# A two-layer graph network: the edges of one node tile are gathered last

**Profiler page.** How to read it: one execution, slowest core, us unless ns; L and a number is a source line. 1 busy time by engine, 2 the same in 40 slices (tenths; PEclk the granted TensorE clock), 3 DMA queues, 4 the chain that set the end, 5 groups by cost and what they waited for, 6 DMA issues and landing times.

```text
span 2882.8 us, 50886 instructions
## 1 busy us (share of the span) xinstructions
PE 2423.4 (84%) x16874; PEld 2207.3 (77%) x16874; DVE 1301.3 (45%) x3284; ACT 1427.3 (50%) x3267; POOL 2105.9 (73%) x2184
## 2 busy tenths in 40 slices
PE   2789999999999986889998998776777778878888
PEld 1568889999999984678877887666666767777777
DVE  7876666666677634532344332111111133333332
ACT  6776655555444325654555544444444444444443
POOL 4577777777777676777777777777777777777774
PEclk8789999999999997999999999888898889989999
DMA  8334444444444446333333334333343444434442
GB/s 248 104 115 116 119 121 126 128 127 122 130 127 123 117 117 212 106 103 107 108 100 107 109 105 117 110 113 111 114 115 114 113 116 116 117 113 118 119 117 79
DMA packets 163609, 345.79 MB, mean 120 GB/s; under 512 B 40011, under 2 KB 93193, under 8 KB 163346
## 3 DMA queue, kind: packets, MB, share of 16 engines
q0 software_dynamic: 104064, 284.04, 34.5%
q1 hardware_dynamic: 58604, 56.08, 6.1%
q10 hardware_dynamic: 678, 2.40, 0.3%
HBM read 315.09 MB, written 27.27 MB: 119 GB/s over the span
## 4 chain that ended last, share of the span: by engine, by line
POOL 34%; PE 13%; issue 12%; DVE 2%; ACT 2%; DMA 1%; DVEq 1%; ACTq 0%
POOL rows L784 34%; PE psum L1797 4%; PE psum L1709 3%; PE psum L1836 3%; PE psum L1672 1%; DVE big L1336 1%; DMA rows<-h_rows,src_idx 1%; ACT big L979 1%; DVEq L1489 0%; ACT onehot L935 0%; DVE big L1498 0%; PE psum L1825 0%; PE psum L1755 0%; DMA rest_rows<-x 0%; ACT onehot L939 0%
## 5 line engine op out<-in xcount | busy, mean ns | idle before, releaser
L784 POOL DMA_INDIRECT rows<-h_rows,src_idx x2166 | 2074.3, 958 | 717.4 <-issue 649.7
L1797 PE MATMUL psum<-onehot,rows 128*128 128x128 f32 x5548 | 846.2, 306 | 295.8 <-DMA rows<-h_rows,src_idx 278.6
L1797 PEld LDWEIGHTS psum<-onehot,rows 128*128 128x128 f32 x5548 | 787.3, 218 | 350.8 <-DMA rows<-h_rows,src_idx 301.7
L1498 DVE TENSOR_TENSOR big<-big,psum 128x256 f32 x792 | 333.5, 421 | 778.1 <-PE psum L1797 652.5
L935 ACT ACTIVATE onehot<-iota_p,typed 128x128 f32<-128x128 f32 x1392 | 425.2, 388 | 469.9 <-PE psum L1797 469.6
L1728 PE MATMUL psum<-onehot,rows 128*128 128x80 f32 x3116 | 455.8, 271 | 25.9 <-DMA rows<-h_rows,src_idx 25.9
L1728 PEld LDWEIGHTS psum<-onehot,rows 128*128 128x128 f32 x3116 | 434.9, 197 | 46.6 <-DMA rows<-h_rows,src_idx 32.0
L1694 PE MATMUL psum<-big 128*128 128x128 f32 x2744 | 415.0, 280 | 8.5 <-DVE big L1319 8.4
L1694 PEld LDWEIGHTS psum<-big 128*128 128x128 f32 x2744 | 396.8, 195 | 22.9 <-DVE big L1319 9.6
L1836 PE MATMUL psum<-store,big 128*128 128x256 f32 x1568 | 346.4, 379 | 0.0
L1836 PEld LDWEIGHTS psum<-store,big 128*128 128x128 f32 x1568 | 297.9, 190 | 40.5
(11 more groups left out here) (174 smaller groups left out, 1559.2 us busy)
## 6 DMA issues: line engine op xcount, KB each, us to landing
rows<-h_rows,src_idx POOLq DMA_INDIRECT x2166
h_rows<-h SPq DMA_DIRECT2D x49, 128.0 KB
rest_rows<-x SPq DMA_DIRECT2D x49, 128.0 KB
w<-rest_rows SPq DMA_DIRECT2D x49, 128.0 KB, 3.0
rows<-in_x_dram SPq DMA_DIRECT2D x12, 512.0 KB, 9.2
h_rows<-big SPq DMA_DIRECT2D x12, 512.0 KB, 5.3
x_in<-in_x_dram SPq DMA_DIRECT2D x48, 128.0 KB
out_dram<-w SPq DMA_DIRECT2D x48, 128.0 KB
```

The source lines that it names most:

```text
L784: pool.indirect_dma_start(out=rows[:, b, k], out_offset=None, in_=table, in_offset=bass.IndirectOffsetOnAxis(ap=of[:, k:k + 1], axis=0),). ...
L1498: nc.vector.tensor_tensor(cols, cols, bank[bin_bank[n]][:, 0:C * P].rearrange("p (r w) -> p r w", r=C * R), ALU.add).then_inc(s_binned, 1)
L1797: mm = nc.tensor.matmul(bank[bin_bank[n]][:, c * P:(c + 1) * P], rows[:, b, k, c * P:(c + 1) * P], onehot[:, seq % 2, k], start=first_one, ...
```

**Old kernel.**

- median of 3 runs: 2882.96 us
- profiled execution: 2884.61 us, span 2882.8 us
- PE (TensorE matmul) busy: 2423.4 us, 84%
- POOL (GpSimd) busy: 2105.9 us, 73%
- ACT (ScalarE) / DVE (VectorE) busy: 1427.3 / 1301.3 us
- gathers, L784: 2166 of 958 ns
- idle before gathers: 717.4 us, of it "issue" 649.7, waiting for matmuls of L1728 (layer 0) 34.9, of L1797 (layer 1) 14.4
- chain that ended last: POOL L784 34%, PE 13%, issue 12%

**Computes.**

```python
# layer 0
h = relu(layernorm(x))
agg = segment_sum(h[src], dst, 6250)
x = x + relu(((1 + eps) * h + agg) @ W1 + b1) @ W2 + b2
# layer 1
h = relu(layernorm(x))
hx = einsum('ni,rio->rno', h, weight)            # 8 relations
agg = segment_sum(hx[edge_type, src], dst, 6250)
x = x + agg * 0.5**0.5 + h_bias + (h @ loop_weight) * 0.5**0.5
```

**Patch.** The gathered groups get a new order: the first two gathered groups of layer 0 (`ASIDE`), and the first four of layer 1 (`ASIDE1`), are gathered last. Their edges all go into one node tile (tile 12, `JOINT`, in layer 0; tile 0 in layer 1), and their sums are added to the hot sums of that tile and not to the ring. That tile is finished last, the others two or four groups earlier. In the last group of each layer every gather has a semaphore of its own, and TensorE multiplies tile by tile, the two column halves in different PSUM banks. Checks of the windows on which this rests are added to those that choose the slow path.

```diff
+    ASIDE, ASIDE1 = 2, 4
+    JOINT = int(node_at(HT)) // P
+    order0 = list(range(HG + ASIDE, NG)) + list(range(HG, HG + ASIDE))
...
+    order1 = list(range(HG1 + ASIDE1, NG)) + list(range(HG1, HG1 + ASIDE1))
...
+    def ring_ready(j):
+
+        for r in range(1, NR - ASIDE):
+            if node_at((HG + ASIDE + r) * KT) - DRIFT >= P * (j + 1):
+                return PRE + r
+        return PRE + NR - ASIDE
+
     def tail_ready(j):
-        for r in range(1, NR):
-            if node_at((HG + r) * KT) - DRIFT >= P * (j + 1):
-                return PRE + r
-        return PRE + NR
+        return PRE + NR if j == JOINT else ring_ready(j)
...
-    merges = {tail_ready(j): j for j in range(NT) if is_hot(j) and is_tail(j)}
+    merges = {ring_ready(JOINT): JOINT}
...
     def final_ready(j):
 
-        for r in range(1, NR1):
-            if node_at((HG1 + r) * KT) - DRIFT >= P * (j + 1):
+        for r in range(1, NR1 - ASIDE1):
+            if node_at((HG1 + ASIDE1 + r) * KT) - DRIFT >= P * (j + 1):
                 return r
-        return NR1
+        return NR1 - ASIDE1
 
     JOIN = final_ready(0)
     finals = {}
-    for r, j in sorted((max(final_ready(j), 0 if j else HOT1 + 2), j) for j in range(NT)):
+    for r, j in sorted((final_ready(j) if j else NR1, j) for j in range(NT)):
...
-                    ).then_inc(s_rows[b], 16)
+                    ).then_inc(s_last[k] if seq in (NR - 1, NR + NR1 - 1) else s_rows[b], 16)
...
-            for g in range(NR):
-                gather(g, HG + g, h0_rows, src_idx[:, HG + g])
+            for n, g in enumerate(order0):
+                gather(n, g, h0_rows, src_idx[:, g])
...
             def add_group(seq, zeroed):
-                at = dve.value_load(ring_i[0:1, HG + seq:HG + seq + 1], min_val=0, max_val=RING - 1)
+
+                aside = seq - (NR - ASIDE)
+                if aside < 0:
+                    at = dve.value_load(ring_i[0:1, order0[seq]:order0[seq] + 1], min_val=0, max_val=RING - 1)
+                else:
+                    at = dve.value_load(aside_i[0:1, aside:aside + 1], min_val=0, max_val=HOTW - W)
+                    dve.wait_ge(s_super, NSUP)
+                    dve.wait_ge(s_merge, len(merges))
...
-                cols = ring[:, :, bass.ds(at, W)]
+                cols = (ring if aside < 0 else hot)[:, :, bass.ds(at, W)]
+                if seq == NR - 1:
+                    nc.vector.tensor_tensor(cols[:, 0], cols[:, 0], bank[GATHER[seq % 2]][:, 0:W], ALU.add)
+                    nc.vector.tensor_tensor(cols[:, 1], cols[:, 1], bank[GATHER[(seq + 1) % 2]][:, W:C * W], ALU.add
+                                            ).then_inc(s_added, 1)
+                    return
...
                 for n in part:
                     c, k = divmod(n, tiles)
...
+                    if seq == NR - 1:
+                        k, c = divmod(n, C)
+                        if c == 0:
+                            pe.wait_ge(s_last[k], 16)
+                        elif k == 0:
+                            pe.wait_ge(s_added, seq)
...
-            def scatter_typed(g, q):
-
-                seq = NR + g - HG1
+            def scatter_typed(r, q):
+
+                seq = NR + r
                 b = seq % SLOTS
                 if q == 0:
-                    pe.wait_ge(s_rows[b], rows_count(seq))
-                    pe.wait_ge(s_typehot, g - HG1 + 1)
-                    if seq == NR:
+                    if r < NR1 - 1:
+                        pe.wait_ge(s_rows[b], rows_count(seq))
+                    pe.wait_ge(s_typehot, r + 1)
...
+                    if r == NR1 - 1 and c == 0:
+                        pe.wait_ge(s_last[k], 32)
+                        if n == LAST_BIN:
+                            pe.wait_ge(s_binned, n - 2)
+                    of = bank[LAST_BANKS[c] if n == LAST_BIN else bin_bank[n]]
```

More of the change, by code:

```diff
@@ L203, in hot_ready @@
                 return -(-(dense_at[i] + 1) // KT)
+    def ring_ready(j):
[3 more added lines that the diff above has]
+        return PRE + NR - ASIDE
     def tail_ready(j):
-        for r in range(1, NR):
-            if node_at((HG + r) * KT) - DRIFT >= P * (j + 1):
-                return PRE + r
-        return PRE + NR
+        return PRE + NR if j == JOINT else ring_ready(j)
     def is_hot(j):
-        return P * j < node_at(HT) + DRIFT + WB
+        return j <= JOINT
     def is_tail(j):
-        return P * (j + 1) > node_at(HT) - DRIFT
+        return j >= JOINT
     plan = {}
-    for ready, j in sorted((hot_ready(j) if is_hot(j) else tail_ready(j), j) for j in range(NT)):
+    for ready, j in sorted((tail_ready(j) if is_tail(j) else hot_ready(j), j) for j in range(NT)):
         r = ready
@@ L257, in gnn_program @@
     assert evacuated_by(clear_at[-1] + 2) < supers[0][1] and counted(LATE - 1) == HT
-    merges = {tail_ready(j): j for j in range(NT) if is_hot(j) and is_tail(j)}
+    merges = {ring_ready(JOINT): JOINT}
+    assert [j for j in range(NT) if is_hot(j) and is_tail(j)] == [JOINT]
     freed = [(r, j) for r in range(ROUNDS) for j in ((merges[r],) if r in merges else ()) + (
@@ L262, in gnn_program @@
     assert ring_tiles == sorted(ring_tiles) and HOTW >= P * (max(merges.values()) + 1)
-    assert len(merges) == sum(1 for j in range(NT) if is_hot(j) and is_tail(j))
     assert all(max(r, tail_ready(j)) == r for r, j in plan.items() if is_tail(j))
@@ L274, in gnn_program @@
     NTB = len(type_bins)
-    type_bins = [(a, z) for a, z in type_bins if a <= (NG - 1) * KT + WHOLE]
-    first_bin = [sum(1 for a, _ in type_bins if a < g * KT) for g in range(NG + 1)]
-    CALM = HG1 + HOT1 + 2
+    bin_at = {a: n for n, (a, _) in enumerate(type_bins)}
+    bins_of = [[b for b in type_bins if b[0] // KT == g and b[0] <= (NG - 1) * KT + WHOLE] for g in order1]
+    type_bins = [b for some in bins_of for b in some]
+    first_bin = [sum(len(some) for some in bins_of[:r]) for r in range(NR1 + 1)]
     bin_bank, bin_former = [], []
-    for n, (a, _) in enumerate(type_bins):
-        bin_bank.append(n % 2 if a < CALM * KT else n % 4)
+    for n in range(len(type_bins)):
+        bin_bank.append(n % 2 if n < first_bin[HOT1 + 2] else n % 4)
         bin_former.append(max((i for i in range(n) if bin_bank[i] == bin_bank[n]), default=None))
+    LAST_BIN = len(type_bins) - 1
+    LAST_BANKS = (bin_bank[LAST_BIN], (bin_bank[LAST_BIN] + 1) % 4)
+    assert first_bin[NR1 - 1] == LAST_BIN
     def bin_needs(n):
+        if n >= first_bin[NR1 - ASIDE1]:
+            return 0
         top = int(node_at(type_bins[n][0]) + DRIFT + WS - 1) // P
@@ L305, in gnn_program, with typed_part @@
     ROUNDS1 = max(finals) + 2
-    assert final_order[0] == 1 and sorted(final_order[k] for k in range(NT) if final_order[k]) == [
+    assert final_order[0] == 1 and final_order[-1] == 0 and finals[NR1] == 0 and sorted(final_order[k] for k in range(NT) if final_order[k]) == [
         j for j in final_order if j]
[L309 to L315, removed]
+    def typed_part(r, q):
+        g, every = order1[r], []
+        for n in range(first_bin[r], first_bin[r + 1]):
+            a, z = type_bins[n][0] - g * KT, min(type_bins[n][1] - g * KT, tiles_of(g))
+            some = [(n, c, k, k == a, k == z - 1) for c in range(C) for k in range(a, z)]
+            every += sorted(some, key=lambda mm: (mm[2], mm[1])) if r == NR1 - 1 else some
         return every[len(every) * q // KT:len(every) * (q + 1) // KT]
@@ L322, in bins_after @@
             return []
-        return [n for n, c, _, _, last_one in typed_part(HG1 + r, q) if c == C - 1 and last_one]
+        return [n for n, c, _, _, last_one in typed_part(r, q) if c == C - 1 and last_one]
     def tiles_of(g):
@@ L328, in group_of @@
     def group_of(seq):
-        return HG + seq if seq < NR else HG1 + seq - NR
+        return order0[seq] if seq < NR else order1[seq - NR]
     def rows_count(seq):
-        return 16 * sum(tiles_of(group_of(n)) for n in range(seq % SLOTS, seq + 1, SLOTS))
+        return 16 * sum(tiles_of(group_of(n)) for n in range(seq % SLOTS, seq + 1, SLOTS) if n != NR - 1)
     h0_rows = nc.dram_tensor("h0_rows", (NT * P, D), F32, kind="Internal").ap()
@@ L375, in gnn_program @@
         zero1 = sb("zero1", [P, 1])
-        check = sb("check", [P, 2, 12])
-        bound = sb("bound", [P, 2, 12])
-        broken = sb("broken", [P, 2, 12])
+        check = sb("check", [P, 2, 16])
+        bound = sb("bound", [P, 2, 16])
+        broken = sb("broken", [P, 2, 16])
         worst = sb("worst", [P, 2])
@@ L528, in gnn_program @@
         s_rows = [sem(f"s_rows{n}") for n in range(SLOTS)]
+        s_last = [sem(f"s_last{n}") for n in range(KT)]
         s_onehot = sem("s_onehot")
@@ L798, in _ @@
             pool.wait_ge(s_h1st, 16 * NT)
-            for g in range(HG1, NG):
-                gather(NR + g - HG1, g, h1_rows, src_idx[:, g])
+            for n, g in enumerate(order1):
+                gather(NR + n, g, h1_rows, src_idx[:, g])
```

(74 more changed lines are left out.)

44 lines of the change are left out of this document (25 added, 19 removed).

**After the run.** New time over old: 0.9973, so close to no change.

| | before | after |
|---|---|---|
| median of 12 runs | 2882.93 us | 2874.26 us |
| range | 2874.96 to 2886.64 | 2871.44 to 2875.66 |
| ratio, 95% interval | | 0.9973, 0.9965 to 0.9982 |
| span of the profiled execution | 2882.8 us | 2873.0 us |

The kernel became 8.7 us faster, where 20 were forecast. The page of the changed kernel, whole-kernel sums first, then the chain's shares and the gathers' row, looks like the one of before: the difference is in a few places.

What follows compares the result with a forecast made beforehand. Both ends of the gathering were taken as bound by what follows the last gather, not by the gathers. 9 us in layer 0 plus 13 at the end minus 2 for finals gave 20: 2863 us, 8 in 10 between 2852 and 2875.

Steps and rivals of the forecast that it cites:

- 9 in layer 0: End of layer 0: some 11 us sooner, less the cost of tile rounds moved ahead of the last gathers; counted as 9 us.
- The end of layer 1: After layer 1's last gather: only tile 0 left, not three products of node tiles; end at 2870 us, 13 us sooner.
- A price for finals that fall into layer 1's counting stretch: Layer 1: finals fall four groups earlier, where TensorE also counts; one more there may cost 2 to 3 us.
- When the last gather of layer 0 lands: End of layer 0: last gather issued at 1063.7 us, its rows there near 1067.5 us with a landing of 2.72 us.
- the prediction's strongest way to a slower kernel: Both layers: finals and rounds moved forward delay later gathers by 8 us several times; near 2895 us; slower 0.03.
- "About 2 us" from landing to the last aggregation: End of layer 0: after the rows land, two matmuls and two adds for the one waiting tile take about 2 us.
- 10 us from the last aggregation to layer 1's first gather: Between the layers: 10 us of chain after the last tile's aggregation, so layer 1 begins near 1080 us.

**Why the prediction was wrong.**

It forecast 20 us: 9 in layer 0, 13 at the end, less 2 for layer 1's finals. Measured were 8.7 us by the medians. In the traces (9.8 us) layer 1 begins 8.5 us later, its gathers take 3.8 us less, and the end is 14.5 us shorter.

- **The end of layer 1: right.** With one node tile left after the last gather, 13 us less were forecast; from the last gather's start to the end it took 16.1 us against 30.6. (The prediction's landing was read 0.95 us too late: the row's 2.72 us count from the start of the gather, not from its end.) With layer 1's part of the change alone the kernel took 2867.37 us against 2881.41, 14 us less. This is the main cause of the measured gain.
- **A price for finals that fall into layer 1's counting stretch: too large.** 2 to 3 us were set for the node tiles that are now finished four groups earlier; the waits of gathers for a buffer stayed as they were (14.5 us against 14.4), and the gathers' stretch became 3.8 us shorter. Of this 2.9 us lie in the 1387 gathers' own time (1329.3 to 1326.4 us) and 1.0 in the gaps between them. Why each gather is a little shorter is not settled; it was not forecast.
- **When the last gather of layer 0 lands: the step that failed.** The prediction left it near 1067.5 us and took off 2 us for tile rounds moved ahead. The last gather started at 1076.5 us and not 1063.7, and its rows were there near 1079.3. GpSimd issues no gather until TensorE has emptied a row buffer, and those waits grew from 34.9 to 48.4 us. Finishing tiles two rounds earlier (a round is the work that goes with one group of gathers) was thought of as more work for TensorE; the part of the price that the runs could take back lay in where the tiles landed. At three places (rounds 35 to 36, 64, and 69 to 70) the norm of a tile now stood on VectorE in front of the last reads of PSUM that complete a count matrix and free a bank; TensorE waited 4.73, 1.70 and 2.80 us for them, and its granted clock stood at about 0.50 for 3.4 to 6.8 us during or right after these waits, so that round 70 took 17.91 us instead of 13.35. The first of these places cost the gathers about 1 us; behind the later two they fell back by 7.4. With these tiles moved back one or two rounds TensorE's waits for such reads from 700 us to the end of round 70 fell from 5.6 to 2.5 us, the last gather started at 1071.8 us and the kernel took 2869.56 us. That tile rounds moved forward hold back the row buffers was the prediction's strongest way to a slower kernel; it expected a tile's 8 us of work each time, and gave a slower kernel 3 in 100.
- **What else delays the last gather.** Set gather by gather beside the kernel before, the changed kernel is 3.0 us late at the 561st of layer 0's 779 gathers, 10.4 at the 753rd and 12.9 at the 764th. The first 3.0 us are no more than traces differ by: the other four kernels with the new order are 0.4 to 4.3 us late there. The 7.4 us in the middle are in the main the moved tiles; with them later, 1.5 to 3.1 us are left. The last 2.5 us go with the order: the short group, of 3 tiles, is now third last, GpSimd reaches the group behind it sooner and waits 2.86 us for a row buffer there (2.85 to 3.92 in all five kernels with the new order), where the old order has no wait after the 753rd. So some 4 to 6 us of the 12.8 stay open between remaining tile work and chance: with all tiles up to 44 in their old rounds the last gather still started at 1072.7 us (though the kernel took 2863.54 us, most of it by a shorter way from there to layer 1, at a granted clock of 1.00 and not 0.57), and falls of the clock come and go between traces of the same layer 0.
- **"About 2 us" from landing to the last aggregation: the second step that failed.** No row stood behind these 2 us. The rows were there near 1079.3 us, and the last tile was aggregated at 1090.28, 11 us later. The sum tile by tile puts the second column half in a second PSUM bank, that bank held the group before, and VectorE emptied it only at 1082.92, behind the norm of the tile before. So 5.94 us of matmuls ran after all the rows had landed, at a mean granted clock of 0.57; the same 30 pieces took 3.59 us at 1.00 in another run. With the last group summed in one bank, half after half, the aggregation came 8.6 us after the last gather's start and not 13.8, and the kernel took 2869.21 us. Even then it came some 6 us after the landing.
- **10 us from the last aggregation to layer 1's first gather: right**, 9.9.

The main cause of the measured outcome is therefore a gain of about 14 us at the end of layer 1, of which layer 0's part took back 5 to 7 us (2867.37 us without it, 2874.26 with it, beside runs of the kernel before of 2881.41 and 2882.93), by waits that the change itself made there. With the two taken away together, tiles moved and one bank, the kernel took 2863.55 us, where the prediction had 2863. That the two agree is in part luck: layer 1's first gather then started 5.4 us earlier than before the change, where 9 us were forecast, and layer 1's gathers took 2.5 us less, where 2 more were forecast.

The Trainium skill's page "PSUM — Partial Sum Buffer", section "The four PSUM rules", says that two sums open at once in the same bank cannot both begin with the flag that clears it. The changed kernel opens the sums of both column halves at once, and gives each a bank of its own; no run here opens both in one bank.

**What to carry to other kernels.**

A unit of work that is moved earlier to shorten a tail lands among other work, and on an in-order engine it stands in front of whatever another engine needs there: read from the trace which wait of the busiest engine ends last in the rounds where it will land, and not only how much work it is. Before a transfer is consumed piece by piece while it lands, ask what else the first piece needs; here it was a bank that was still full, and the plain order was 5 us faster. And a change with two independent parts is to be run with one part alone, since a gain in one can hide a loss in the other.

**What the runs showed of the hardware.**

Where TensorE had waited a short time, the lower clock behind it could cost more than the wait. After a wait of 1.70 us (at 722.15) the granted clock stood at about half from 722.4 to 725.8 us, and around waits of 2.80 and 1.13 us (at 778.65 and 781.00) from 780.4 to 787.2; 14 pieces of the same product took 3.20 and 3.36 us there, against 1.83 us for 14 pieces at full clock in the kernel before. Such falls did not come at the same places in every trace of the same program part: layer 0 as before showed a granted clock of 1.00 from 772.4 to 775.8 us in one trace and 0.51 in another. Its last gather still started at 1063.7 and 1063.3 us: the second trace's gathers were 2.0 us behind at the 681st and 0.5 ahead again at the 721st. A single lengthened round is therefore no proof of a cause. The start of the last gather alone is none either, as it lies 2.5 and 3.1 us apart in two pairs of traces whose programs are the same up to there. The moved tiles count because TensorE's waits for VectorE fell by 3 us in both pairs that differ by them, and the last gather, counted from the first of its trace, came 4.9 us earlier in one pair and 5.0 in the other (by the start alone 1076.5 to 1071.8, and 1074.0 to 1068.7).
